# A fused retention and feed-forward kernel on one core: the result of batch 6 is stored in two halves instead of in one transfer

## The chip, the core and the metric

The kernel runs on one core of one Trainium2 chip. The metric is the device time in microseconds (us); the median of three runs before the change is 194.79 us (194.39 to 194.93). The engines are named as the profile names them: PE (TensorE), DVE (VectorE), ACT (ScalarE), POOL (GpSimd), and SP (SyncE), which here only issues transfers and waits. The transfers themselves are carried by 16 DMA engines that all queues share.

## The reference

The input x has 8 batches of 512 rows and 256 columns, in float32. Two layers follow each other, each added to its own input:

```
x = x + retention(layernorm(x))      # Wq, Wk, Wv, decaying state per head, group norm, Wo
x = x + clip(layernorm(x) @ sign(W).T * scale + bias, -100, 100)
```

In the first, `S = g * S + k v^T` and `y = S q` run over the 512 rows of a batch for each of 8 heads, the outputs are normalised per head over the batch, scaled, shifted and multiplied by Wo. The second is one 256 x 256 product with a matrix of signs. The output has the shape of x: each batch is 512 KB.

## The kernel before, in words

A batch is held as four tiles of 128 rows (tile t of 4) with 256 columns each. The order of work on every engine is written out by hand: each engine has small functions for steps, and a list of calls such as `store(3); store(4); ...` fixes their sequence. Engines are tied together only by semaphores. Batches are staggered, so that the projections of a later batch run beside the feed-forward step of an earlier one.

What the change touches is the very end. Batch 7 is the last one (`LAST` is 7). Batches 0 to 5 get their final sum on POOL (`add_x1`, which counts up `res_ok`). Batch 6 gets it on DVE, in two calls of `late_sum(half)` at L815 to L819, each of which adds two of the four tiles into `res[0]` and counts up `res_dve`. Batch 7 is finished tile by tile: `last_clip` on DVE (L899), then `last_sum` on POOL for tiles 0 and 2 (L1346, counts up `res_pool`) and on DVE for tiles 1 and 3 (L903, counts up `res_dve`), into `fl`. On DVE the order of these last steps is

```
late_sum(0); last_clip(0); late_sum(1); last_clip(1); last_clip(2); last_sum(1); last_clip(3); last_sum(3)
```

SP issues every store. One SP queue issues its transfers in the written order, and a wait holds back everything behind it. `store(b)` (L300 to L306) sends a whole batch of 512 KB; for batch 6 it first waits for both entries of `LATE_RES`, that is for both halves of the sum (L304, L305). `store_last(t)` (L308 to L310) sends one tile of batch 7, 128 KB, after its entry of `LAST_RES`. After the last issue SP waits until all stores have landed (L337, L338), and then all engines meet at the end of the program. A store counts up its semaphore by 16 when it has landed, one for each DMA engine; `stored[0]` counts even batches, `stored[1]` odd ones.

Of the kernel before, what the change touches and what calls it, by code (L numbers as in the profile page):

```python
# [14 lines left out]
B = 8  # L15
# [17 lines left out]
def build(nc, x, wq_n, wk_n, wv_n, wo_t, ffn_t, columns, ffn_rows, decay_q, decay_k, squares, out):  # L33
# [3 lines left out]
    out_v = out.rearrange("b (j p) c -> b p j c", p=P)  # L37
    halves = lambda w: w.rearrange("(k p) n -> p k n", p=P)

    with ExitStack() as ctx:  # L40
        def sb(name, shape, dt=F32):
            return ctx.enter_context(nc.sbuf_tensor(name, shape, dt))

        def sem(name):
            return ctx.enter_context(nc.semaphore(name))
# [113 lines left out]
        res = [sb(f"res{p}", [P, NT, D]) for p in range(2)]  # L159
# [23 lines left out]
        LAST = B - 1  # L183
# [7 lines left out]
        stored = [sem(f"stored{p}") for p in range(2)]  # L191
# [35 lines left out]
        rs2_ok, nb2_ok, bias_ok, res_ok = sem("rs2_ok"), sem("nb2_ok"), sem("bias_ok"), sem("res_ok")  # L227
# [18 lines left out]
        LATE_RES = [(res_dve, 1), (res_dve, 2)]  # L246
        LAST_RES = [(res_pool, 1), (res_dve, 3), (res_pool, 2), (res_dve, 4)]

        def need(eng, done, count):
            if count > 0:  # L250
                eng.wait_ge(done, count)
# [6 lines left out]
        def two(half):  # L258
            return slice(2 * half, 2 * half + 2)
# [11 lines left out]
        def _(sp):  # L271
# [4 lines left out]
            def load_x1(b):  # L276
                need(sp, res_ok, 2 * (b - 2))
                sp.dma_start(x1[b % 3][:, :, :], x_v[b]).then_inc(x1_in[b % 3], 16)

            def transpose_x(b):  # L280
                for done in (q_ps, k_ps, v_ps):
                    sp.wait_ge(done, 2 * b - 2)
                for part, done in enumerate((xh_sb, xl_sb)):
                    sp.wait_ge(done, b - 1)
                    sp.dma_start_transpose(xT[b % 2][:, part, :, :, :].rearrange("p j k t -> p (j k) t"),
                                           xt[:, part, :, :].rearrange("p j c -> p (j c)")).then_inc(xT_in[b % 2], 16)

            def transpose_x2(b):
                need(sp, ffn_ps, 2 * b)
                for part, done in enumerate((hi_sb, lo_sb)):  # L290
                    sp.wait_ge(done, b + 1)
                    sp.dma_start_transpose(x2T[:, part, :, :, :].rearrange("p j k t -> p (j k) t"),
                                           x2t[:, part, :, :].rearrange("p j c -> p (j c)")).then_inc(x2T_in, 16)
# [4 lines left out]
                sp.dma_start(bias_rows[:, :], bias_parts[0:1, :, :]).then_inc(bias_in, 16)  # L298

            def store(b):  # L300
                if b < LAST - 1:
                    sp.wait_ge(res_ok, 2 * b + 2)
                else:
                    for sum_ok in LATE_RES:  # L304
                        sp.wait_ge(*sum_ok)  # L305
                sp.dma_start(out_v[b], res[b % 2][:, :, :]).then_inc(stored[b % 2], 16)  # L306

            def store_last(t):  # L308
                sp.wait_ge(*LAST_RES[t])
                sp.dma_start(out_v[LAST][:, t, :], fl[:, t, :]).then_inc(stored[LAST % 2], 16)  # L310
# [21 lines left out]
            load_x(4); transpose_x(2); load_x(5); transpose_x(3); load_x(6); transpose_x(4); load_x(7)  # L332
            transpose_x(5); bias_to_rows(); transpose_x2(0); transpose_x2(1); transpose_x(6); load_x1(3)
            transpose_x2(2); load_x1(4); store(0); transpose_x(7); store(1); transpose_x2(3); store(2); load_x1(5)
            transpose_x2(4); load_x1(6); transpose_x2(5); load_x1(7); store(3); store(4); store(5); store(6)
            store_last(0); store_last(1); store_last(2); store_last(3)
            sp.wait_ge(stored[0], 16 * (B // 2))  # L337
            sp.wait_ge(stored[1], 16 * (B // 2 - 1 + NT))  # L338

        @block.tensor  # L340
# [1107 lines left out]
```

## Time and profile before

| what | value |
|---|---|
| median of three runs | 194.79 us (194.39 to 194.93) |
| the profiled execution's own time | 195.75 us |
| span of the profiled execution | 193.5 us |
| busy share of PE, DVE, ACT, POOL | 94%, 84%, 70%, 47% |
| stores of a whole batch | 7 of 512 KB, median 4.8 us from issue to landing |
| stores of a tile of batch 7 | 4 of 128 KB, median 2.6 us from issue to landing |

The profile is one execution. Its own time is 2.25 us above its span, and 0.96 us above the median of the runs; durations are read from it, and the difference that they give is then taken off the median. Times in the rows are microseconds from the start of the span. In the timeline a row of SP's queue is the time in which SP issues the transfer, not the time in which it runs. The DMA share is the mean busy share of the 16 DMA engines, so one engine alone is 0.06.

### The profile page before, as it was taken

Reading aid. Unit: us, or ns where it says so; the run is one execution under the profiler, and the core shown is the slowest. Engines: PE = TensorE matmul, PEld = TensorE weight load, DVE = VectorE, ACT = ScalarE, POOL = GpSimd, SP = SyncE. Lnnn points to the kernel's source line nnn. Section 1 sums busy time; section 2 is a strip of 40 time slices with the busy share of each in tenths; the row PEclk is TensorE's granted clock in tenths of the full one; section 3 lists DMA queues with packets and bytes.
Section 4 is the critical chain, followed back from the end, with each engine's and each line's share of the span. In section 5 each row is a group of like instructions: output and inputs, shape, how many; then the busy total and the mean of one; then the engine's idle time right before and its main releaser. Section 6 shows DMA issues by size and latency. Waiting matters only on the chain.

```text
span 193.5 us, 6871 instructions
## 1 busy us (share of the span) xinstructions
PE 181.1 (94%) x2680; PEld 131.7 (68%) x2680; DVE 163.2 (84%) x430; ACT 135.5 (70%) x338; POOL 91.3 (47%) x145
## 2 busy tenths in 40 slices
PE   7678999999999999999999999999999999889981
PEld 2335856848866876885888778588668878537670
DVE  1989997678899968797999877998998999768993
ACT  2358879789798797986577649974978368645550
POOL 3434325616707582220089548325563467455631
PEclk9999999999999999999999999999999999969998
DMA  6986091963217306052002860389526173284216
GB/s 191 349 275 217 9 323 62 160 162 58 98 31 100 108 2 114 3 63 49 3 3 54 113 167 0 59 208 231 109 54 202 38 94 112 47 217 173 70 42 219
DMA packets 40854, 22.20 MB, mean 115 GB/s; under 512 B 26099, under 2 KB 40182, under 8 KB 40822
## 3 DMA queue, kind: packets, MB, share of 16 engines
q1 hardware_dynamic: 40550, 21.51, 46.1%
q8 instruction: 21, 0.34, 0.7%
q10 hardware_dynamic: 272, 0.26, 0.4%
q14 instruction: 11, 0.09, 0.2%
HBM read 11.28 MB, written 4.19 MB: 80 GB/s over the span
## 4 chain that ended last, share of the span: by engine, by line
PE 74%; DVE 13%; DMA 4%; issue 3%; ACT 3%; POOL 1%; DVEq 0%; ACTq 0%; POOLq 0%
PE ps L369 20%; PE ps L386 9%; PE ps L410 9%; PE ps L500 8%; PE ps L443 6%; PE ps L514 5%; PE ps L451 4%; PE ps L397 3%; PE ps L424 2%; DMA x2T<-x2t 2%; PE ps L486 2%; PE ps L588 2%; DMA xs<-x 2%; DVE st L991 1%; PE ps L597 1%
## 5 line engine op out<-in xcount | busy, mean ns | idle before, releaser
L369 PE MATMUL ps<-xT,w16T 128*128 128x512 f16 x192 | 45.4, 379 | 1.2 <-ACT w16T L1223 0.8
L715 DVE TENSOR_TENSOR probs<-ps,sq 128x1024 f32<-128x1024 f32 x32 | 38.6, 1215 | 3.1 <-PE ps L410 2.9
L369 PEld LDWEIGHTS ps<-xT,w16T 128*128 128x128 f16 x192 | 17.5, 98 | 20.5 <-ACT w16T L1223 2.1
L386 PE MATMUL ps<-w16T,xT 128*128 128x256 f16 x192 | 23.3, 273 | 0.0
L1326 POOL TENSOR_TENSOR res<-f,x 128x512 f32<-128x512 f32 x12 | 16.6, 1390 | 12.2 <-DVE f L803 12.2
L1315 POOL TENSOR_TENSOR rs<-ve,neg_half 128x4 f32<-128x4 f32 x7 | 7.7, 1105 | 28.2 <-DVE ve L788 28.2
L386 PEld LDWEIGHTS ps<-w16T,xT 128*128 128x128 f16 x192 | 18.5, 98 | 3.2 <-issue 0.4
L1168 ACT ACTIVATE xn<-x,nb,rs 128x256 f32<-128x256 f32 x28 | 14.5, 590 | 7.2 <-POOL nb L1317 7.2
L410 PE MATMUL ps<-qT,kT 32*128 32x128 f32 x512 | 18.8, 283 | 0.7 <-DVE kT L704 0.7
L410 PEld LDWEIGHTS ps<-qT,kT 32*128 32x128 f32 x512 | 15.8, 186 | 4.3 <-issue 4.3
L1321 POOL TENSOR_TENSOR f<-f,rows_f 128x512 f32<-128x512 f32 x12 | 15.8, 1320 | 5.9 <-DVE f L798 5.9
L1161 ACT ACTIVATE unread<-x,nm 128x256 f32<-128x256 f32 x28 | 13.9, 500 | 4.4 <-DVE nm L783 4.3
L1295 POOL TENSOR_SCALAR xn<-xs,nm,rs 128x256 f32<-128x256 f32 x28 | 15.5, 564 | 2.8 <-DVE xt L682 2.2
L500 PE MATMUL ps<-wo,yh 128*128 128x256 f16 x112 | 16.8, 272 | 0.0
L443 PE MATMUL ps<-probs,v 128*32 128x128 f32 x480 | 16.2, 275 | 0.0
L1119 ACT COPY v<-ps 128x512 f32<-128x512 f32 x16 | 9.4, 586 | 8.5 <-PE ps L386 8.5
L443 PEld LDWEIGHTS ps<-probs,v 128*32 128x32 f32 x480 | 12.4, 109 | 3.2 <-issue 2.8
L1136 ACT COPY wide_state<-state 32x192 f32<-32x192 f32 x32 | 11.1, 347 | 4.7 <-DVE state L726 4.4
L774 DVE SCALAR_TENSOR_TENSOR x<-ps,out_scale,x 128x256 f32<-128x256 f32 x28 | 12.4, 479 | 1.1 <-PE ps L500 1.0
L514 PE MATMUL ps<-wsign,x2T 128*128 128x256 f16 x96 | 12.8, 282 | 0.2
L732 DVE BATCH_NORM_STATS2 gst<-y 128x6 f32<-128x256 f32 x28 | 10.5, 416 | 2.9 <-ACT y L1142 2.8
L1102 ACT ACTIVATE unread<-xs,nm 128x256 f32<-128x256 f32 x24 | 11.9, 498 | 0.8 <-POOL nm L1277 0.8
(168 smaller groups left out, 399.5 us busy)
## 6 DMA issues: line engine op xcount, KB each, us to landing
x<-x SPq DMA_DIRECT2D x8, 512.0 KB, 4.3
xs<-x SPq DMA_DIRECT2D x7, 512.0 KB, 3.4
res_out<-res SPq DMA_DIRECT2D x7, 512.0 KB, 4.8
dq<-decay_q SPq DMA_DIRECT2D x1, 512.0 KB, 5.8
dk<-decay_k SPq DMA_DIRECT2D x1, 512.0 KB, 7.7
res_out<-fl SPq DMA_DIRECT2D x4, 128.0 KB, 2.6
xs<-x ACTq DMA_DIRECT2D x1, 256.0 KB, 3.6
xs<-x SPq DMA_DIRECT2D x1, 256.0 KB, 3.2
```

The lines of the kernel that those rows point to most:

```text
L369: mm = pe.matmul(ps[:, n, :], w16T[m][:, pw, k, chunk(g)], xT[b % 2][:, px, :, k, :], start=(k == 0 and i == 0), stop=(k == KC - 1 and i = ...
L386: mm = pe.matmul(ps[:, n, j * D:(j + 1) * D], xT[b % 2][:, px, t, k, :], w16T[2][:, pw, k, :], start=(i == 0), stop=(i == 3 * KC - 1))
L410: mm = pe.matmul(ps[:, h, c % 2 * D + g * P:c % 2 * D + (g + 1) * P], kT[b % 2][rows, g, chunk(c)], qT[b % 2][rows, g, chunk(c)], start=Tr ...
L443: mm = pe.matmul(ps[h * DH:(h + 1) * DH, Y + pair, at:at + P], v[b % 2][:, c, g * P + h * DH:g * P + (h + 1) * DH], probs[c][:, h, g, :], ...
L500: mm = pe.matmul(ps[:, n, j * D:(j + 1) * D], (yh, yl)[py][:, k, chunk(t)], wo16[:, pw, k, :], start=(i == 0), stop=(i == 3 * KC - 1))
L514: mm = pe.matmul(ps[:, n, j * D:(j + 1) * D], x2T[:, part, t, k, :], wsign[:, k, :], start=(i == 0), stop=(i == 2 * KC - 1))
L715: dve.tensor_tensor(probs[c][:, :, :, :], ps[:, 0:HG, at:at + D].rearrange("p h (g t) -> p h g t", g=KC), causal.rearrange("p (a e t) -> p ...
L1161: act.activation(unread2[:, j, :], x1[b % 3][:, j, :], ACT.Square, bias=nm2[:, j:j + 1], accum_out=sqr2[:, j:j + 1]).then_inc(sqr2_ok, 1)
L1168: ins = act.activation(xn2[:, j, :], x1[b % 3][:, j, :], ACT.Identity, bias=nb2[:, j:j + 1], scale=rs2[:, j:j + 1])
L1295: ins = pool.tensor_scalar(xn[:, j, :], xs[b % 2][:, j, :], nm1[b % 2][:, j:j + 1], rs1[:, j:j + 1], ALU.add, ALU.mult)
L1321: pool.tensor_tensor(f[:, two(half), :], f[:, two(half), :], by_tile(1), ALU.add).then_inc(bias_ok, 1)
L1326: pool.tensor_tensor(res[b % 2][:, two(half), :], f[:, two(half), :], x1[b % 3][:, two(half), :], ALU.add).then_inc(res_ok, 1)
```

## The change

`store` loses its branch for batch 6. A new function `store_late(half)` waits for one half of the sum and sends two of the four tiles, 256 KB. It is called for both halves where `store(6)` stood. As `stored[0]` now receives one increment of 16 more, the final wait is raised by 16. Nothing is changed on PE, DVE, ACT and POOL.

```diff
             def store(b):
-                if b < LAST - 1:
-                    sp.wait_ge(res_ok, 2 * b + 2)
-                else:
-                    for sum_ok in LATE_RES:
-                        sp.wait_ge(*sum_ok)
+                sp.wait_ge(res_ok, 2 * b + 2)
                 sp.dma_start(out_v[b], res[b % 2][:, :, :]).then_inc(stored[b % 2], 16)
+
+            def store_late(half):
+
+                sp.wait_ge(*LATE_RES[half])
+                sp.dma_start(out_v[LAST - 1][:, two(half), :], res[0][:, two(half), :]).then_inc(stored[0], 16)
...
-            transpose_x2(4); load_x1(6); transpose_x2(5); load_x1(7); store(3); store(4); store(5); store(6)
+            transpose_x2(4); load_x1(6); transpose_x2(5); load_x1(7); store(3); store(4); store(5); store_late(0); store_late(1)
             store_last(0); store_last(1); store_last(2); store_last(3)
-            sp.wait_ge(stored[0], 16 * (B // 2))
+            sp.wait_ge(stored[0], 16 * (B // 2 + 1))
             sp.wait_ge(stored[1], 16 * (B // 2 - 1 + NT))
```

On SP's queue, the end of the program before; `res0` is the buffer of batch 6, `res1` that of batches 3 and 5, `fl` holds batch 7, and the shapes are partitions x tiles x columns:

```order
L306 DMA res_out<-res1 128x4x256 [waits res_ok]
L306 DMA res_out<-res0 128x4x256 [waits res_dve]
L310 DMA res_out<-fl 128x256 [waits res_pool]
L310 DMA res_out<-fl 128x256 [waits res_dve]
L310 DMA res_out<-fl 128x256 [waits res_pool]
L310 DMA res_out<-fl 128x256 [waits res_dve]
L40 UNCONDITIONAL_BRANCH [waits stored1,stored0]
```

The same place of SP's queue after the change:

```order
L302 DMA res_out<-res1 128x4x256 [waits res_ok]
L307 DMA res_out<-res0 128x2x256 [waits res_dve] x2
L311 DMA res_out<-fl 128x256 [waits res_pool]
L311 DMA res_out<-fl 128x256 [waits res_dve]
L311 DMA res_out<-fl 128x256 [waits res_pool]
L311 DMA res_out<-fl 128x256 [waits res_dve]
L40 UNCONDITIONAL_BRANCH [waits stored1,stored0]
```

One issue of four tiles has become two issues of two tiles, each with a wait of its own; the four stores of batch 7 stand behind them in the same order as before.

## Rows read from the trace of the kernel before

**Rows 1.** Page: span; transfers (KB each, median us to landing).

```profile
span 193.5 us, 6871 instructions
...
res_out<-fl SPq DMA_DIRECT2D x4, 128.0 KB, 2.6
```

**Rows 2.** Waits of SP's queue, 186 to 193.5 us: us in total, times, longest.

```profile
SPq L305 <- DVE res L818: 5.7, 1, 5.7
SPq L338 <- DMA res_out<-fl: 2.0, 1, 2.0
```

**Rows 3.** Chain of waits, 188 to 194 us: start, length, what.

```profile
187.86 1.52 PE ps L588 x7
...
189.87 0.43 DVE fl L903
```

**Rows 4.** DVE and POOL timeline, 186.3 to 190.5 us: start, length.

```profile
186.37 0.69 DVE L818 TENSOR_TENSOR res<-f,x 128x512 f32<-128x512 f32 x1
...
187.30 0.68 DVE L818 TENSOR_TENSOR res<-f,x 128x512 f32<-128x512 f32 x1
...
189.87 0.43 DVE L903 TENSOR_TENSOR fl<-fl,x 128x256 f32<-128x256 f32 x1
...
189.05 0.83 POOL L1346 TENSOR_TENSOR fl<-fl,x 128x256 f32<-128x256 f32 x1 [0.48 <-DVE fl L899]
```

**Rows 5.** Timeline of SP's queue, one issue each: start, length of the issue.

```profile
181.94 0.37 SPq L306 DMA_DIRECT2D res_out<-res  x1
...
188.08 0.37 SPq L306 DMA_DIRECT2D res_out<-res  x1
188.90 0.34 SPq L310 DMA_DIRECT2D res_out<-fl  x1
189.33 0.66 SPq L310 DMA_DIRECT2D res_out<-fl  x1
190.04 0.45 SPq L310 DMA_DIRECT2D res_out<-fl  x1
190.54 0.45 SPq L310 DMA_DIRECT2D res_out<-fl  x1
```

**Rows 6.** Source line 306: landing of the store issued at 181.94 us.

```profile
DMA to landing us min/median/max: 2.9/2.9/2.9
```

**Rows 7.** Source line 310: landing of the store issued at 190.54 us.

```profile
DMA to landing us min/median/max: 2.5/2.5/2.5
```

**Rows 8.** Windows: stretch, busy time by engine, clock, DMA share, GB/s.

```profile
182.70:182.85 0.15, 0.15 (x4) 0.14 (x2) 0.15 (x1) 0.00 (x0) 0.04 (x1) 1.00 0.08 27
182.85:182.95 0.10, 0.10 (x3) 0.09 (x2) 0.10 (x3) 0.00 (x0) 0.00 (x0) 1.00 0.70 236
...
184.40:184.50 0.10, 0.10 (x2) 0.10 (x2) 0.10 (x1) 0.00 (x0) 0.10 (x1) 1.00 0.13 31
...
188.08:188.95 0.87, 0.87 (x5) 0.76 (x5) 0.65 (x3) 0.00 (x0) 0.49 (x1) 1.00 0.00 0
...
189.00:192.00 3.00, 0.37 (x2) 0.00 (x0) 1.15 (x3) 0.00 (x0) 0.83 (x1) 0.95 1.03 341
192.00:192.10 0.10, 0.00 (x0) 0.00 (x0) 0.00 (x0) 0.00 (x0) 0.00 (x0) 0.50 0.61 195
...
192.20:192.55 0.35, 0.00 (x0) 0.00 (x0) 0.00 (x0) 0.00 (x0) 0.00 (x0) 0.50 0.07 23
192.55:193.02 0.47, 0.00 (x0) 0.00 (x0) 0.00 (x0) 0.00 (x0) 0.00 (x0) 0.50 0.00 0
```

**Rows 9.** DMA queues in 190.70 to 190.72 us: packets, MB, share of 16 engines.

```profile
q14 instruction: 1, 0.01, 98.1%
```

**Rows 10.** Source line 306, first three stores; a slow issue early.

```profile
L306 SPq DMA_DIRECT2D res_out<-res x3: 372/516/722, 127.3 to 145.8; - x3
...
4.81 0.89 SPq L321 DMA_DIRECT2D sq<-squares  x1
```

## The prediction, made before the changed kernel was run

> **What bounds the kernel now.** I read from the end backwards, because the change sits in the last 6 us. The reader is to look first at the page's span, 193.5 us [rows 1], and then at the waits of SP's queue. Two of them matter. SP waits 5.7 us for the second half of batch 6's sum, with the whole 512 KB store behind that wait, and at the very end 2.0 us for the last store of batch 7 to land [rows 2]. The chain of waits is read third: it runs over the last matmuls of PE and ends with DVE's last sum, which starts at 189.87 and takes 0.43, so all computing is over at 190.30 [rows 3]. The span ends 3.2 us later. So there is a tail with no compute in it, and the question is what sets its length.
>
> The timeline of SP and the windows say it. The last four stores are issued at 188.90, 189.33, 190.04 and 190.54, behind the 512 KB store at 188.08 [rows 5]. The last lands 2.5 us after its issue, at 190.54 + 2.5 = 193.04 [rows 7]; from there to the span's end, 0.46 us, the engines only meet. In the windows the DMA engines move nothing from 188.08 to 188.95, then work at a share of 1.03 and 341 GB/s from 189.0 to 192.0 without a gap, and drop to 0.61 between 192.0 and 192.1 [rows 8]. A gapless 3 us is a queue: 512 KB plus four times 128 KB, 1.05 MB, divided by 341 GB/s is 3.07 us, which is the stretch from 188.98 to 192.05. The transfers set that stretch, not the moment at which the last tile was ready.
>
> One more thing is in those windows. From 192.20 to 192.55 the share is 0.07 at 23 GB/s, and after 192.55 it is zero [rows 8]. A sixteenth is 0.0625, and 341/16 is 21 GB/s: one of the 16 engines is still working through its part alone, about 0.45 us after the others. At 190.70 the trace has a packet of another kind among the data, an instruction transfer on queue 14 that occupies one engine [rows 9]. I take it, as an inference, for what put that engine behind. A store has landed only when its slowest engine has.
>
> **What a store costs when nothing is ahead of it.** The store issued at 181.94 met an empty queue. Its first packets show near 182.85, 0.9 us after the issue; only a remnant is left in 184.40 to 184.50 [rows 5, 8]; it landed 2.9 us after the issue [rows 6]. Its 524,288 bytes at 341 GB/s are 1.54 us. So a store alone costs 2.9 - 1.54 = 1.36 us that don't depend on its size (0.9 ahead of the data, about 0.45 behind them) and its bytes. For 128 KB that makes 1.36 + 0.385 = 1.75 us. The last store took 2.5. The difference, 0.75 us, is what the queue ahead of it cost: about 0.3 us of waiting for earlier data (its data could have been out at 190.54 + 0.9 + 0.38 = 191.82, the bulk ended at 192.06) and 0.45 us of the late engine.
>
> **The change part by part.** The change removes one issue of 512 KB at 188.08 and adds two of 256 KB; bytes and sizes of packets stay, and so does all work on PE, DVE, ACT and POOL.
>
> First half. Its sum starts at 186.37 and takes 0.69, so it is done at 187.06 [rows 4]. SP has nothing before it since 182.31 (181.94 + 0.37) and would issue about 0.1 us later, as it does now after the second half (187.30 + 0.68 = 187.98, issue at 188.08) [rows 4, 5]: at 187.16, for 0.37 us, done at 187.53. That extra issue ends 0.55 us before the next one; it costs nothing, covered by SP's own waiting. Its data run from 188.06, for 262,144 bytes / 341 GB/s = 0.77 us, to 188.83, in a stretch where the DMA engines are idle now.
>
> Second half. Issued at 188.08 as before, data from 188.98 to 189.75. Now it is 256 KB that stand ahead of batch 7 at this point and not 512 KB, 0.77 us less.
>
> The four tiles, with the issue times left as they are: data of the first cannot come before 188.90 + 0.9 = 189.80 and run to 190.18; the second 190.23 to 190.61; the third 190.94 to 191.32; the fourth 191.44 to 191.82. Each now finds the queue empty, and gaps of 0.33 and 0.12 us appear. So the whole 0.77 us can't be won: from here the issue of the last store decides. It lands at 190.54 + 1.75 = 192.29, against 193.04: 0.75 us earlier.
>
> The late engine. If the instruction packet comes at 190.70 again, it now hits an engine that is idle until 190.94. A hold of at most 0.45 us lasts to 191.15, the third tile's part ends there at 191.53, the fourth's at 191.91, 0.09 us late. Landing at 192.29 to 192.38, a gain of 0.66 to 0.75. If instead it falls behind 191.3, the full 0.45 us stays and the gain is 0.30.
>
> The issues themselves. Those at 189.33 and 190.04 to 190.54 take 0.66 and 0.45 us, and the last starts right behind the third, though its sum was ready at 190.30 [rows 4, 5]. The first, after a pause, takes 0.34. If a shorter queue shortens them, the third could follow POOL's sum at 189.88 (189.05 + 0.83), the last one would be issued at about 190.40, and 0.15 more is won; if the added outstanding store lengthens them, see below. I take zero, since the issue just ahead of the last one took 0.45, between the 0.37 of a lone store and the median of 0.516 of three others [rows 5, 10], and bound it by 0.15 won and, from the other side, by the longest rows.
>
> The extra half megabyte moving under the last matmuls: between 188.06 and 188.83 transfers now run beside PE, DVE and POOL. The nearest rows are the windows around 182.85 to 184.40, where the same traffic runs and PE stays busy [rows 8]; I cost it at zero, with 0.1 us as the upper bound from the POOL addition at 189.05, whose 0.83 us is the only one there that I can't place [rows 4].
>
> Sum: -0.7 us (between 0.66 and 0.75), inside a tail that all of the change lies in. The profiled execution took 195.75 us, 2.25 above its span; the changed one should take 195.05, with a span of 192.8. Taken off the median of the runs, 194.79 - 0.7 = 194.1.
>
> A rule that speaks against it: the Trainium skill, "DMA: Bandwidth & Descriptors", section "Rules for kernel authors", advises to coalesce many small transfers into one large one, as each brings a fixed part of its own. By this trace that part is 1.36 us [rows 5, 6, 8], and on the path it would make 195.5 of the sum; it is the last rival below. The row that decides is the tail itself: five stores are issued and landed in 193.04 - 188.08 = 4.96 us, less than five fixed parts of 1.36 (6.8 us) even without any bytes, so fixed parts overlap here.
>
> **The rivals.**
>
> The late engine is no part of the gain. Either the instruction packet falls into the last two stores again, or ordinary executions mostly don't have it and the profiled one was unlucky. Then only the queueing of 0.3 us and perhaps the 0.15 of issues go: 194.35 to 194.5, centre 194.4. For it: one packet in one execution is thin evidence, and the profiled execution is 0.96 us above the median. Against it: instruction transfers come with the program and not with chance.
>
> The 2.5 us belong to a small store by itself. All four of 128 KB took a median of 2.6 us [rows 1]; were that their own price, queue or not, the last would land at 193.04 again and nothing would change: 194.8. Against it: 512 KB landed in 2.9 alone, so 128 KB in 2.5 would leave 384 KB only 0.4 us, three times the rate of the windows.
>
> Slower: SP's issues get longer with one more store outstanding. Issues of stores have taken 0.72 us, and one at the start 0.89 [rows 10]. From 188.90 on three issues and their steps of 0.05 us stand ahead of the last. It starts to lose time when the last is issued after 193.04 - 1.75 = 191.29, which is (191.29 - 188.90) / 3 = 0.80 us for each step where 0.55 is seen. At 0.94 each it is issued at 191.72, lands at 193.47, and the kernel takes 195.2. For it: rows 5 and 10 show issues that stretch when several stand close together. Against it: the stores outstanding are smaller, and the first half has landed near 189.3, before the second tile is issued.
>
> Slower, the fixed part of the added store not overlapped: the second half's data would wait until the first half has landed, and everything behind is late by one fixed part of 1.36 us, 194.1 + 1.36 = 195.5. The five stores in 4.96 us exclude it almost wholly. It is what the rule of the Trainium skill named above comes to here.
>
> **How the numbers follow.** Forecast, the tail shorter by 0.7 us, 194.1: 0.50. Late engine not gained, 194.4: 0.33. Own price of small stores, 194.8: 0.11. Longer issues, 195.2: 0.05. Fixed part on the path, 195.5: 0.01. What a measurement of this kernel can tell from no change is about 0.3%, 0.58 us, so the forecast stands only 0.1 us on the far side of that line: I give 0.42 of its 0.50 to faster, and 0.03 of the second case. Faster 0.45, slower 0.06, the same 0.49. The range goes from 193.8 (0.15 us of shorter issues and a low median) to 194.85, which takes in the second and third cases.
>
> **What would show it.** In the profile of the changed kernel: SP issues one store of 256 KB near 187.2 and one near 188.1, the four tiles at unchanged times (steps of the issues); DMA share near 1 from about 188.06, and gaps after 190.6 (the queue is gone); the last store lands 1.75 us after its issue and not 2.5 (the heart of it); no lone engine at 0.06 after the bulk (late engine); DVE's last sum still ends near 190.3 (no contention). A landing of 2.5 us with gaps ahead of it would refute the forecast; a share of 1 up to 192 would mean that the first half was not sent early; a last issue later than 191.3 is the slower case.

## The result, and the profile after

The changed kernel takes 193.83 us (median of 12 runs, 193.39 to 195.19), the kernel before 194.84 us beside it (12 runs, 194.23 to 196.35). The ratio is 0.9944, with a 95% interval of 0.9918 to 0.997: faster by 0.56%, 1.0 us between the medians. The forecast was 194.1 us and its range held the time, but it gave no measurable change the largest chance (0.49), and that was wrong. The profiled execution took 194.89 us with a span of 192.7 us; both are 0.8 to 0.9 us less than before. But the mean clock granted to TensorE was 0.987 in the profile before and 1.00 in this one, so the whole spans are not a fair pair, and the stretches at the end are read instead.

The page of the changed kernel, span and stores (KB each, median us from issue to landing), to be held against [rows 1]:

```profile
span 192.7 us, 6871 instructions
...
res_out<-res SPq DMA_DIRECT2D x2, 256.0 KB, 2.4
res_out<-fl SPq DMA_DIRECT2D x4, 128.0 KB, 2.0
```

Its timeline, each issue of SP (start, length), DVE's second half of batch 6's sum, its last sum, and the addition on POOL, to be held against [rows 4, 5]:

```profile
187.10 0.37 SPq L307 DMA_DIRECT2D res_out<-res  x1
188.04 0.37 SPq L307 DMA_DIRECT2D res_out<-res  x1
188.86 0.34 SPq L311 DMA_DIRECT2D res_out<-fl  x1
189.35 0.34 SPq L311 DMA_DIRECT2D res_out<-fl  x1
189.94 0.33 SPq L311 DMA_DIRECT2D res_out<-fl  x1
190.34 0.41 SPq L311 DMA_DIRECT2D res_out<-fl  x1
...
187.33 0.68 DVE L819 TENSOR_TENSOR res<-f,x 128x512 f32<-128x512 f32 x1
189.89 0.42 DVE L904 TENSOR_TENSOR fl<-fl,x 128x256 f32<-128x256 f32 x1
189.07 0.83 POOL L1347 TENSOR_TENSOR fl<-fl,x 128x256 f32<-128x256 f32 x1 [0.48 <-DVE fl L900]
```

The first half leaves at 187.10. DVE's last sum ends at 189.89 + 0.42 = 190.31, where it was 190.30. That the two agree so closely is chance, as the experiments will show; what can be compared is the stretch from the end of batch 6's sum to there, 2.3 us in both (187.98 to 190.30, now 188.01 to 190.31). But the last store is issued at 190.34, where it was 190.54, and it lands 1.8 us later, where it was 2.5 [rows 7]. SP's issues after the first tile take 0.34 and 0.33, where they took 0.66 and 0.45.

The windows of the same kernel (stretch, busy time by engine, clock, DMA share, GB/s), to be held against [rows 8]:

```profile
188.00:188.80 0.80, 0.80 (x5) 0.69 (x4) 0.57 (x3) 0.08 (x1) 0.59 (x1) 1.00 0.97 317
188.90:190.00 1.10, 0.49 (x3) 0.09 (x1) 0.96 (x4) 0.00 (x0) 0.83 (x1) 1.00 0.97 320
190.00:190.20 0.20, 0.00 (x0) 0.00 (x0) 0.20 (x1) 0.00 (x0) 0.00 (x0) 1.00 0.65 205
190.60:190.80 0.20, 0.00 (x0) 0.00 (x0) 0.00 (x0) 0.00 (x0) 0.00 (x0) 1.00 0.27 82
...
191.20:191.30 0.10, 0.00 (x0) 0.00 (x0) 0.00 (x0) 0.00 (x0) 0.00 (x0) 1.00 0.42 123
...
191.80:192.18 0.38, 0.00 (x0) 0.00 (x0) 0.00 (x0) 0.00 (x0) 0.00 (x0) 1.00 0.00 0
```

Nothing that is transferred has disappeared; 256 KB of it have moved: the engines are busy from 188.0, when they had been idle, and from 190 on there are dips to 0.65, 0.27 and 0.42. That is a queue that has run empty. Nothing moves after 191.80, and there is no stretch at 0.07 with one engine left.

One number makes the traces comparable, and the experiments are read by it: the tail, from the end of DVE's last sum to the end of the span. It was 193.50 - 190.29 = 3.21 us before and is 192.66 - 190.31 = 2.35 us now (read from the traces, right to about 0.01 us; the page rounds the span to 192.7). It has three parts: how late the last store is issued after the sum (0.25, now 0.03), how long it takes to land (2.48, now 1.84), and the meeting of the engines (0.48 in both). The tail became 0.86 us shorter: 0.22 of it are the issue, 0.64 the landing.

### The profile page after: what moved, and what is told of

Its sections match the earlier page's. It is cut to its first block, busy times and chain, and to the rows that moved or that the text cites. A ratio compares the mean times of both kernels' runs of the same rounds, so it can differ in the third digit from the quotient of the medians.

```text
span 192.7 us, 6871 instructions
## 1 busy us (share of the span) xinstructions
PE 180.1 (93%) x2680; PEld 131.2 (68%) x2680; DVE 163.2 (85%) x430; ACT 135.4 (70%) x338; POOL 91.7 (48%) x145
## 4 chain that ended last, share of the span: by engine, by line
PE 64%; DVE 15%; DMA 9%; ACT 4%; issue 3%; POOL 1%; SPq 1%; DVEq 0%; ACTq 0%; POOLq 0%
PE ps L370 17%; PE ps L501 8%; PE ps L411 8%; PE ps L387 8%; PE ps L444 5%; DMA x2T<-x2t 5%; PE ps L515 4%; PE ps L452 3%; PE ps L398 3%; DMA xT<-xt 2%; PE ps L425 2%; PE ps L589 2%; DMA xs<-x 2%; PE ps L487 2%; DVE st L992 1%
## 5 line engine op out<-in xcount | busy, mean ns | idle before, releaser
L515 PE MATMUL ps<-wsign,x2T 128*128 128x256 f16 x96 | 12.1, 273 | 1.4 <-DMA x2T<-x2t 1.4
```

The lines of the kernel that those rows point to most:

```text
L515: mm = pe.matmul(ps[:, n, j * D:(j + 1) * D], x2T[:, part, t, k, :], wsign[:, k, :], start=(i == 0), stop=(i == 2 * KC - 1))
```

## The experiments

All of these are worked out in the same way from one profile each, in us. An "instruction packet" is a transfer of 8 KB that the profile lists as `q14 instruction` and not with the data, as in [rows 9]. Each trace has one that stays 2.4 to 2.7 us ahead of the end of DVE's last sum, and one behind it that moves from kernel to kernel; "packet" is the start of the moving one, relative to the end of DVE's last sum. "None" means that no such packet comes in the tail.

| kernel | last sum ends | issue late | landing | tail | packet |
|---|---|---|---|---|---|
| before | 190.29 | 0.25 | 2.48 | 3.21 | +0.42 |
| before, again (e5) | 188.51 | 0.23 | 2.48 | 3.19 | +0.41 |
| changed | 190.31 | 0.03 | 1.84 | 2.35 | -0.41 |
| changed, again (e1) | 188.99 | 0.03 | 1.84 | 2.35 | -0.41 |
| two halves, both late (e2) | 190.45 | 0.43 | 2.25 | 3.16 | +0.37 |
| four quarters (e3) | 189.44 | 0.99 | 1.83 | 3.30 | -0.79 |
| batch 6 not stored (e4) | 189.22 | 0.22 | 1.91 | 2.61 | +0.56 |
| batch 7 in one store (e6) | 190.16 | 0.09 | 2.92 | 3.48 | -0.46 |
| before, tiles from ACT (e7) | 189.04 | 0.16 | 2.56 | 3.22 | +0.42 |
| quarters, tiles from ACT (e8) | 189.23 | 0.03 | 2.31 | 2.82 | -0.95 |
| changed, tiles from ACT (e9) | 190.69 | 0.03 | 1.83 | 2.37 | -0.44 |
| before, batch 5 in halves (e10) | 189.27 | 0.65 | 2.03 | 3.16 | -0.89 |
| changed, batch 5 not stored (e11) | 189.30 | 0.03 | 1.84 | 2.35 | -0.15 |
| changed, batch 5 in halves (e12) | 188.50 | 0.03 | 1.80 | 2.31 | -1.36 |
| before, 8 more waits (e13, e17) | 189.24, 189.88 | 0.23 | 1.98 | 2.69, 2.70 | none |
| before, 24 more waits (e14) | 189.19 | 0.23 | 1.99 | 2.70 | none |
| changed, 8 more waits (e15, e18) | 189.08, 190.46 | 0.03 | 1.79, 1.80 | 2.30, 2.31 | none |
| changed, 24 more waits (e16) | 190.83 | 0.03 | 1.79 | 2.29 | none |

The column of the last sum is a result too. The end of the last sum differs by 2.3 us between executions, also between two of one kernel (190.29 and 188.51), while the tail repeats within 0.02 us wherever a kernel was profiled twice. Most of the wandering goes with the clock that TensorE was granted, as the last pair of runs will show. What precedes the tail is the same code everywhere except for the few waits or stores named.

**Is it the time at which the first half leaves, or the splitting?** The first run repeats the changed kernel.

> The changed kernel again, as the measure for the others. Theory (the first half's data leave before batch 7 needs the DMA engines, so the last store meets an empty queue): last store issued 2.0 to 2.05 us after DVE's last clip starts or near 190.35, landing 1.8 us later, ratio to before 0.995 to 0.997 (0.6 to 1.0 us less). Rival (part of the 1.01 us between the medians was spread between runs): 0.8 us or less, since the two profiled spans differ by 0.8.

Measured: 0.9961 (0.9927 to 0.9994), tail 2.35 us. The second keeps the two transfers and takes the early departure away:

```diff
-                sp.wait_ge(*LATE_RES[half])
+                sp.wait_ge(*LATE_RES[1])
```

> Batch 6 is still stored in two transfers of 256 KB, but both wait for the second half of its sum, so that nothing leaves early. Theory (it is the 0.94 us by which the first half leaves earlier that pays): the DMA engines are busy without a gap from about 189 to 192, the last store lands 2.3 to 2.5 us after its issue, and the time is that of before, within 0.3 us. Rival (splitting alone pays, smaller transfers): the time is that of the changed kernel, 0.8 to 1.0 us less than before. Second question, the length of the issues behind a full queue: if they stretch with the bytes outstanding, the second tile's issue takes 0.66 us again.

Measured: 1.0004 (0.9977 to 1.003), tail 3.16 us. Its issues of SP (start, length):

```profile
188.17 0.37 SPq L307 DMA_DIRECT2D res_out<-res  x1
188.58 0.47 SPq L307 DMA_DIRECT2D res_out<-res  x1
189.50 0.34 SPq L311 DMA_DIRECT2D res_out<-fl  x1
189.90 0.44 SPq L311 DMA_DIRECT2D res_out<-fl  x1
...
190.88 0.53 SPq L311 DMA_DIRECT2D res_out<-fl  x1
```

Two of its windows, columns as above:

```profile
189.10:191.70 2.60, 0.43 (x2) 0.02 (x1) 1.21 (x4) 0.00 (x0) 0.83 (x1) 0.98 1.03 341
...
192.40:192.75 0.35, 0.00 (x0) 0.00 (x0) 0.00 (x0) 0.00 (x0) 0.00 (x0) 0.50 0.07 23
```

The gapless 341 GB/s is back, and so is the lone engine at 0.07. Splitting alone pays nothing; that the first half leaves 0.94 us earlier is what pays. Two things change with it, though: the queue of data, and the packet, which stands at +0.37 here and at -0.41 in the changed kernel, with the same number of instructions on SP. They are taken apart further down. The second tile's issue took 0.44 here, where 0.66 was expected if issues stretch with the bytes sent; but the first came 0.77 us after its sum, so the second fell later into the queue, and the four together were later than before, not earlier.

**What would be won without any store of batch 6?** The store is left out, so half of the last megabyte is not written:

```diff
-            transpose_x2(4); load_x1(6); transpose_x2(5); load_x1(7); store(3); store(4); store(5); store_late(0); store_late(1)
+            transpose_x2(4); load_x1(6); transpose_x2(5); load_x1(7); store(3); store(4); store(5)
...
-            sp.wait_ge(stored[0], 16 * (B // 2 + 1))
+            sp.wait_ge(stored[0], 16 * (B // 2 - 1))
```

> Leaves out the store of batch 6 altogether, so its output is not written. Upper bound of what any handling of that store can give. Theory (the changed kernel has already removed the whole queue ahead of the last tile): the same time as the changed kernel, within 0.2 us, last landing again 1.8 us after its issue. Rival (256 KB in two pieces still hold the last store back): 0.3 us or more faster than the changed kernel.

Measured: 0.9977 (0.9952 to 1.0002), tail 2.61 us, which is worse than the changed kernel's 2.35, so both expectations fell by the tail. The medians don't show it: 194.41 us here, 194.51 for the changed kernel beside it. With less to move, nothing queued and the same compute ahead, the last two issues were late (start, length):

```profile
189.06 0.33 SPq L311 DMA_DIRECT2D res_out<-fl  x1
189.44 0.42 SPq L311 DMA_DIRECT2D res_out<-fl  x1
```

The window ahead of the third shows the DMA engines idle:

```profile
188.90:189.05 0.15, 0.00 (x0) 0.00 (x0) 0.15 (x1) 0.00 (x0) 0.00 (x0) 1.00 0.00 0
```

The third tile's sum was signalled at 188.83, its issue started at 189.06. So an issue can be late for a reason that is no queue of data. And the packet, 0.56 us behind the last sum here, fell among the last stores.

**How far can the splitting go?** Batch 6 in four quarters:

```diff
-            def store_late(half):
-                sp.wait_ge(*LATE_RES[half])
-                sp.dma_start(out_v[LAST - 1][:, two(half), :], res[0][:, two(half), :]).then_inc(stored[0], 16)
+            def store_late(t):
+                sp.wait_ge(*LATE_RES[t // 2])
+                sp.dma_start(out_v[LAST - 1][:, t, :], res[0][:, t, :]).then_inc(stored[0], 16)
...
-            transpose_x2(4); load_x1(6); transpose_x2(5); load_x1(7); store(3); store(4); store(5); store_late(0); store_late(1)
+            transpose_x2(4); load_x1(6); transpose_x2(5); load_x1(7); store(3); store(4); store(5); store_late(0); store_late(1); store_late(2); store_late(3)
...
-            sp.wait_ge(stored[0], 16 * (B // 2 + 1))
+            sp.wait_ge(stored[0], 16 * (B // 2 + 3))
```

> Batch 6 is stored in four transfers of 128 KB, two after each half of the sum: two issues more than the changed kernel. Theory (issues and fixed parts overlap, and the queue is empty anyway when the last tile is ready): the same time as the changed kernel, within 0.2 us; the four issues end near 188.9, just before the first tile's. Rival (each added transfer brings a price of its own): slower than the changed kernel by 0.2 us or more, seen as later issues of the four tiles of batch 7.

Measured: 0.999 (0.9956 to 1.0025), tail 3.30 us. The whole gain is lost, and all of it to SP's issues (start, length):

```profile
186.22 0.34 SPq L307 DMA_DIRECT2D res_out<-res  x1
186.61 0.87 SPq L307 DMA_DIRECT2D res_out<-res  x1
187.94 0.33 SPq L307 DMA_DIRECT2D res_out<-res  x1
188.32 0.42 SPq L307 DMA_DIRECT2D res_out<-res  x1
188.79 0.62 SPq L311 DMA_DIRECT2D res_out<-fl  x1
189.46 0.43 SPq L311 DMA_DIRECT2D res_out<-fl  x1
...
190.43 0.45 SPq L311 DMA_DIRECT2D res_out<-fl  x1
```

Eight issues take 4.7 us, one of them 0.87 and one 0.62, and the last starts 0.99 us after its sum; it then lands in 1.8 us like that of the changed kernel. This is the slower rival of the prediction (longer issues), with a price of 0.95 us of tail (3.30 against 2.35), at two issues more than the change makes. The theory of this run missed. The kernel as a whole was not slower than before because it kept the 0.65 us of the shorter landing.

**What does a store cost alone?** All of batch 7 in one transfer after the last sum:

```diff
-            store_last(0); store_last(1); store_last(2); store_last(3)
+            for sum_ok in LAST_RES:
+                sp.wait_ge(*sum_ok)
+            sp.dma_start(out_v[LAST], fl[:, :, :]).then_inc(stored[1], 16)
...
-            sp.wait_ge(stored[1], 16 * (B // 2 - 1 + NT))
+            sp.wait_ge(stored[1], 16 * (B // 2))
```

> From the changed kernel: batch 7 is stored in one transfer of 512 KB after its last sum, instead of four of 128 KB. Theory (a store costs 1.36 us plus its bytes at 341 GB/s when nothing is ahead of it): issued right after the last sum it lands 2.9 us later, tail 2.9 + 0.5 = 3.4 us, 1.05 us more than the changed kernel and 0.2 more than before. Rival (a small store has a price of 2.5 us of its own, and many small ones cost more than one large): tail 3.0 or less.

Measured: 1.0027 (1.0 to 1.0054), tail 3.48 us, landing 2.92 us, 2.9 on the page's line:

```profile
res_out<-fl SPq DMA_DIRECT2D x1, 512.0 KB, 2.9
```

512 KB land in 2.92, 128 KB in 1.84; the difference of 1.08 us is 393,216 bytes at 364 GB/s. Size and what stands in the queue make the price of a store, and there is none of 2.5 us for a small one as such. The second rival is out.

**Is it the queue of SP or the data?** The kernel before, with the tiles of batch 7 issued by ACT's queue:

```diff
-            store_last(0); store_last(1); store_last(2); store_last(3)
...
+            for t in range(NT):
+                act.wait_ge(*LAST_RES[t])
+                act.dma_start(out_v[LAST][:, t, :], fl[:, t, :]).then_inc(stored[LAST % 2], 16)
```

> From the kernel before: batch 6 in one transfer on SP's queue as before, but the four tiles of batch 7 are issued by ACT's queue. It parts the data queue from the length of SP's issues. Theory 1 (the 512 KB of data still in the engines set the end): the DMA engines are again busy without a gap until 192.05 and the tail stays at 2.8 to 3.2 us. Theory 2 (late issues on SP set it): the last store is issued within 0.1 us of its sum and lands 1.8 us later, tail 2.35.

Measured: 1.0014 (0.9981 to 1.0048), tail 3.22 us. The four issues on ACT's queue (start, length):

```profile
187.35 0.35 ACTq L1272 DMA_DIRECT2D res_out<-fl  x1
188.08 0.58 ACTq L1272 DMA_DIRECT2D res_out<-fl  x1
188.70 0.46 ACTq L1272 DMA_DIRECT2D res_out<-fl  x1
189.20 0.47 ACTq L1272 DMA_DIRECT2D res_out<-fl  x1
```

Two of its windows:

```profile
187.80:190.75 2.95, 0.32 (x2) 0.00 (x0) 1.10 (x3) 0.00 (x0) 0.83 (x1) 1.00 1.03 342
190.90:191.25 0.35, 0.00 (x0) 0.00 (x0) 0.00 (x0) 0.00 (x0) 0.00 (x0) 1.00 0.07 23
```

The issues stretch on ACT's queue as they did on SP's (0.58, 0.46, 0.47 against 0.66, 0.45, 0.45), although ACT's queue held nothing else. And 341 GB/s without a gap set the end. Theory 1 held: with 512 KB under way, the tail does not depend on the queue that issues (3.22 against 3.21 us), and the lengths of the issues hardly do.

The kernel with four quarters gets the same edit:

> From the kernel with batch 6 in four quarters, whose tail was 3.30 us with the last store issued 0.98 us after its sum: the four tiles of batch 7 are issued by ACT's queue instead of SP's. Theory (each queue issues its transfers one after the other, about 0.5 us each, and SP's eight were too many in a row): the last tile is issued within 0.1 us of its sum and the tail is back at 2.35 to 2.45 us. Rival (what is limited is shared by both queues, or is the number of transfers under way): the issues stretch on ACT too and the tail stays above 2.9.

Measured: 0.9999 (0.9965 to 1.0032), tail 2.82 us. The last tile was issued 0.03 us after its sum, so the row of eight issues on one queue was what made the quarters late. The landing took 2.31 us, as one engine again finished alone:

```profile
191.00:191.30 0.30, 0.00 (x0) 0.00 (x0) 0.00 (x0) 0.00 (x0) 0.00 (x0) 1.00 0.05 17
```

The expected 2.35 to 2.45 us of tail were missed by that. The packet stood at -0.95 here, so one ahead of the last sum can cost too. The same edit in the changed kernel:

> From the changed kernel: the four tiles of batch 7 are issued by ACT's queue, which is idle by then. A candidate to beat it: the first tile's issue, 0.25 us after POOL's sum on SP, can follow it at once. Theory (only the last store decides, and it already follows its sum within 0.03 us): no gain, tail 2.35 to 2.4 us if the instruction packet does not fall behind the last issue, 2.6 to 2.85 if it does, as it did in the last kernel that issued from ACT. Rival (parting the queues helps): tail 2.3 or less.

Measured: 0.9958 (0.9927 to 0.9989), tail 2.37 us. Nothing more is won: the last issue was punctual already.

**Is the lone engine chance?**

> The kernel before, unchanged, for a second profile and for the spread of the runs. Measured in the trace is the tail, from the end of DVE's last sum to the end of the span: 3.21 us before, 2.35 in the changed kernel. Theory (the tail is set by the stores, so it repeats, while what precedes it varies by over 1 us from run to run): tail 3.0 to 3.3 us, ratio 1.000 within 0.3%. On the lone DMA engine: if it belongs to the program, the bulk again ends some 0.45 us before the last packet; if it was chance, the tail is near 2.8.

Measured: 1.000 (0.9963 to 1.0036), tail 3.19 us, packet and issues at the same places within 0.02 us, lone engine again. It belongs to the program. Three kernels then moved SP's stream of instructions upstream of the tail. First, batch 5 of the kernel before in two halves, far ahead of the tail:

```diff
+            def store_halves(b):
+                for half in range(2):
+                    sp.wait_ge(res_ok, 2 * b + half + 1)
+                    sp.dma_start(out_v[b][:, two(half), :], res[b % 2][:, two(half), :]).then_inc(stored[b % 2], 16)
...
-            transpose_x2(4); load_x1(6); transpose_x2(5); load_x1(7); store(3); store(4); store(5); store(6)
+            transpose_x2(4); load_x1(6); transpose_x2(5); load_x1(7); store(3); store(4); store_halves(5); store(6)
...
-            sp.wait_ge(stored[1], 16 * (B // 2 - 1 + NT))
+            sp.wait_ge(stored[1], 16 * (B // 2 + NT))
```

> From the kernel before: batch 5 is stored in two halves instead of one transfer, 6 us ahead of the tail; batch 6 stays one transfer. This adds one issue to SP's stream of instructions, as the change does, and leaves the 1 MB at the end as it is. Theory (the instruction packet comes where SP's stream stands, and it is what makes one DMA engine late): it moves from 0.4 us after the last sum to about 0.4 us before it, but since the queue has no gaps that engine stays behind all the same: lone engine still there, tail 3.1 to 3.25. Rival (its place alone pays): tail 2.8.

Measured: 194.65 us in one run, tail 3.16 us. The packet moved as expected, but the lone engine was gone, which I had not expected, and the tail stayed long for another reason: SP issued batch 6's store 0.50 us after its sum and then took 0.95 us over one issue (start, length):

```profile
187.46 0.37 SPq L306 DMA_DIRECT2D res_out<-res  x1
...
188.43 0.95 SPq L315 DMA_DIRECT2D res_out<-fl  x1
```

Its windows, with the bulk and what follows it:

```profile
188.40:191.40 3.00, 0.00 (x0) 0.00 (x0) 0.84 (x2) 0.00 (x0) 0.46 (x1) 1.00 1.03 341
191.50:191.90 0.40, 0.00 (x0) 0.00 (x0) 0.00 (x0) 0.00 (x0) 0.00 (x0) 1.00 0.01 3
```

From the issue of batch 6's store to the last landing it took 4.49 us (187.46 to 191.95), where the kernel before takes 4.94 (188.08 to 193.02): 0.45 us is what the lone engine cost, by the one profile of e10.

Second, the changed kernel without batch 5's store:

```diff
-            transpose_x2(4); load_x1(6); transpose_x2(5); load_x1(7); store(3); store(4); store(5); store_late(0); store_late(1)
+            transpose_x2(4); load_x1(6); transpose_x2(5); load_x1(7); store(3); store(4); store_late(0); store_late(1)
...
-            sp.wait_ge(stored[1], 16 * (B // 2 - 1 + NT))
+            sp.wait_ge(stored[1], 16 * (B // 2 - 2 + NT))
```

> Leaves out the store of batch 5, so that part of the output is not written. From the changed kernel, one issue less in SP's stream, 6 us ahead of the tail, in which nothing is changed. Theory (the instruction packet comes where SP's stream stands): it falls about 0.4 us behind the last sum, as in the kernel before, makes one engine late and the tail 2.6 us instead of 2.35, with the last issue within 0.05 us of its sum. Rival (the packet keeps its place, and the 2.61 us tail without batch 6's store had another cause): tail 2.35.

Measured: 193.88 us in one run, tail 2.35 us, packet only 0.26 us later, at -0.15. My theory missed: one issue less moved the packet by a third of the distance and not behind the last issue.

Third, the changed kernel with `store_halves(5)` in place of `store(5)`:

> From the changed kernel: batch 5 too is stored in two halves, one issue more in SP's stream, 6 us ahead of the tail. Theory (the packet moves with the stream): it comes about 1 us or more before the last sum, where a late engine can catch up in the gaps, and the tail stays at 2.35 us. Rival (each added issue costs): tail 2.5 or more.

Measured: 193.03 us in one run, tail 2.31 us, packet at -1.36, as the theory had it.

Against the changed kernel's -0.41, leaving issues out made the packet later (-0.15 in e11, +0.56 in e4), and adding some made it earlier (-0.79 in e3, -1.36 in e12), though not in proportion; e2 adds that with the same instructions it comes later when SP is held up. The packet goes with the place in SP's stream and with the time at which SP reaches it.

**The separation that counts.** Eight waits that are long fulfilled, ahead of `store(3)`, move SP's stream and nothing else (the page counts them as 4 instructions, and 24 as 12):

```diff
-            transpose_x2(4); load_x1(6); transpose_x2(5); load_x1(7); store(3); store(4); store(5); store(6)
+            transpose_x2(4); load_x1(6); transpose_x2(5); load_x1(7)
+            for _ in range(8):
+                sp.wait_ge(first_x_in, 16)
+            store(3); store(4); store(5); store(6)
```

> From the kernel before: SP's stream has 8 fulfilled waits more, ahead of the store of batch 3. Theory (position in the stream): the lateness of the last issue changes, from 0.25 us to anything from 0.03 to 0.65, and the instruction packet leaves its place 0.4 us behind the last sum. Rival (the data queued ahead stretch the issues): last issue again 0.23 to 0.25 us late, landing 2.48 us later, tail 3.2.

> From the kernel before, 24 fulfilled waits instead of 8. Theory (position): the instruction packet of the tail comes before batch 7's stores or not at all, no lone engine, landing 2.0 to 2.1 us after the last issue, and so a tail of 2.75 if that issue is punctual. Rival (queued data): the same as with 8, tail 3.2.

Measured: tails of 2.69 and 2.70 us. The kernel before has a tail shorter by 0.5 us, with no transfer and no sum changed. The DMA queues of e13 from 189 to 192 us (packets, MB, share) have one line only, where an instruction packet would stand as queue 14:

```profile
q1 hardware_dynamic: 746, 0.68, 69.1%
```

The packet has not gone. In the kernel before there is none around 175 us; in e13 it stands there, and the queues from 175.40 to 175.42 us show it:

```profile
q14 instruction: 1, 0.01, 96.6%
```

In e14 it comes at 173.49. That is 14 and 16 us ahead of the last sum.

The issues of its tiles (start, length):

```profile
187.55 0.39 SPq L310 DMA_DIRECT2D res_out<-fl  x1
188.28 0.65 SPq L310 DMA_DIRECT2D res_out<-fl  x1
188.97 0.46 SPq L310 DMA_DIRECT2D res_out<-fl  x1
189.47 0.44 SPq L310 DMA_DIRECT2D res_out<-fl  x1
```

And its windows:

```profile
188.00:191.00 3.00, 0.32 (x2) 0.00 (x0) 1.10 (x3) 0.00 (x0) 0.83 (x1) 1.00 1.03 341
...
191.15:191.40 0.25, 0.00 (x0) 0.00 (x0) 0.00 (x0) 0.00 (x0) 0.00 (x0) 1.00 0.00 0
```

Queue 14 is missing from the tail, the lone engine with it (0.00 after 191.15). But the second tile's issue still takes 0.65, the others 0.46 and 0.44, and the last is still 0.23 us late. So the theory of the position was right for the packet and the landing and wrong for the issues, whose lengths stayed as they were. The same in the changed kernel:

> From the changed kernel, 8 fulfilled waits more ahead of the store of batch 3. Theory (position): the first tile's issue, 0.25 us behind its sum, changes its lateness, the packet comes earlier; as the queue is empty for the last tile the tail stays 2.3 to 2.4 us unless a stall falls on the last issue, which would make it up to 2.6. Rival (queued data): nothing changes, 2.35.

> From the changed kernel, 24 fulfilled waits. Theory (position): as with 8, tail 2.3 to 2.4 us, with the packet ahead of the tail. Rival (queued data): nothing changes in any issue, tail 2.35.

Measured: tails of 2.30 and 2.29 us. The first tile's issue became punctual, the last one already was, and the missing packet is worth 0.05 us (landing 1.79 against 1.84); that an engine which is held up catches up in a gap is the reading of it. The issues of the tiles in e15 (start, length):

```profile
187.39 0.34 SPq L311 DMA_DIRECT2D res_out<-fl  x1
...
188.71 0.33 SPq L311 DMA_DIRECT2D res_out<-fl  x1
189.12 0.41 SPq L311 DMA_DIRECT2D res_out<-fl  x1
```

Held against e13, which also has the waits and no packet, this is the comparison in which only the change itself differs, the packet being out of both: the second tile's issue took 0.34 us and not 0.65, the last one was 0.03 us late and not 0.23. So the data queued ahead do stretch these issues.

Both with 8 waits were then timed beside each other.

> The kernel before with 8 fulfilled waits more in SP's stream, now timed. Theory (the packet costs the kernel before 0.5 us in every run): ratio 0.9974, between 0.996 and 0.999, tail 2.70 us again. Rival (the packet hurts only the profiled executions): ratio 1.000.

> The changed kernel with 8 fulfilled waits more, timed beside the other. Theory: tail 2.30 us, 0.9 us less than the kernel before and 0.4 less than that with 8 waits: ratio 0.9953. Rival (the packet hurts only profiled executions): 0.4 us less than before, ratio 0.998.

Measured: 0.9994 (0.9962 to 1.0026) and 0.9973 (0.9944 to 1.0001), tails 2.70 and 2.31 us. The tails repeat. The ratios alone don't decide, since the first interval holds the theory's 0.9974 and the rival's 1.000 alike, and the second 0.9953 and 0.998; the 12 runs of the last kernel are spread over 1.9 us (193.52 to 195.42), twice what is to be measured.

The spread has a cause that the traces show. In five of the profiles (before, e2, e9, e16, e18) the clock granted to TensorE was 0.50, that is 1.2 GHz, from about 171.2 to 174.6 us; in the others it stayed at 1.00, 2.4 GHz, there. The window 171.30 to 174.50 us in the kernel before, then in e1:

```profile
171.30:174.50 3.20, 3.20 (x12) 1.52 (x11) 1.41 (x9) 2.18 (x7) 1.91 (x3) 0.50 0.88 273
171.30:174.50 3.20, 3.20 (x24) 2.15 (x22) 2.38 (x14) 2.04 (x7) 2.08 (x4) 1.00 0.81 234
```

The same 3.20 us hold 12 matmuls in the first and 24 in the second. From 165 to 171.2 us it had been busy for 4.66 and 4.71 us, so what it did just before does not tell the two apart. The last sum ended at 190.29 to 190.83 in the five, and at 188.50 to 189.88 in thirteen of the other fifteen (190.16 in e6 and 190.31 in the changed kernel I can't place). All this lies far ahead of what the edits touch. So the runs can be sorted by their mean granted clock, which falls into two groups, 0.991 or less and 0.994 or more, and compared within each (median in us, number of runs):

| kernel | clock 0.994 or more | clock 0.991 or less |
|---|---|---|
| before | 194.62 (16) | 196.13 (7) |
| before, 8 more waits (e17) | 194.21 (7) | 195.71 (5) |
| changed, 8 more waits (e18) | 193.67 (5) | 195.00 (7) |

The waits alone gain 0.41 and 0.42 us, and with the change it is 0.95 and 1.13. Taken over both groups, as a weighted mean of the differences, that is 0.35 us (95% interval, by drawing the runs of each group again, 0.15 to 0.56) and 0.95 us (0.81 to 1.09). The tails give 0.5 and 0.9. The rivals' 0 and 0.4 us lie outside: the packet costs ordinary executions too. The sorting was thought of after the results, but it uses nothing but each run's clock. In the same way e1, the changed kernel, comes out 0.91 us below the kernel before (0.67 to 1.15), and e9 0.75 us (0.45 to 1.04).

## Why the prediction came out as it did

- **The tail is a queue of data.** Right. With both halves late it is there, with the first half early it has gaps. But the 0.3 us that the last store was said to wait for earlier data were 0.19 (landing 1.98 in e13, 1.79 in e15, both without the packet).
- **The extra issue costs nothing.** Right for one: it ended at 187.47, 0.57 us ahead of the next. With two more the price would have been 0.95 us.
- **No contention.** Right: from the end of batch 6's sum to the end of the last one, in which the first half's data now move, it is 2.3 us in both, and the addition on POOL took 0.83 in both.
- **1.75 us for a store of 128 KB on an empty queue.** 1.84 us. Of the 0.09 us too little, 0.05 are the packet (1.79 without it, e15), and the rest is rounding in the 2.9 us (2.92 in e6) and what I can't place.
- **Landing 0.66 to 0.75 us sooner.** 0.64 us.
- **Issues, taken as zero and bounded by 0.15 won.** This is the step that failed. They gave 0.22 us, more than the bound. I had read the third issue as bound by the issue ahead, which was right, but then let the lengths stand as they were; the data queued ahead made them (0.65 in e13 against 0.34 in e15 for the second tile), and the change sends half of these data away early. Term by term the forecast of 0.7 us lacked 0.22 and was 0.06 too high, which makes the 0.86 us that the traces show.
- **The late engine: 0.45 us, gained if the packet keeps its time.** The size was right (0.5 us between e5 and e13, 0.45 in e10). The place was not: I had it come at the same time and be absorbed by a gap of 0.33 us. Relative to the last sum it came 0.83 us earlier (-0.41 against +0.42), ahead of the data of the last two stores, since SP reached its place sooner. So this part of the gain came out right by luck: the mechanism that was to bring it is not the one that did. I had also counted it to a third of the chances as something that would not be gained. It is in both profiles of the kernel before, and the times sorted by clock show it in the others; and it is over half of what the change gave: of 0.86 us, 0.40 are the queue (2.70 to 2.30 us, without packet in both), and 0.46 that the kernel before has a packet that costs 0.5 us where the changed one has one that costs 0.05.
- **The fixed part of the added store on the path, 1.36 us.** No run with two halves shows it: the changed kernel's tail is shorter by 0.86 us, not longer. At four quarters the gain is used up by issues. The Trainium skill, "DMA: Bandwidth & Descriptors", section "Rules for kernel authors", advises to coalesce many small transfers into one large one; the two halves go against that advice (tail 2.35 us) and the four quarters bear it out (3.30 us).
- **The chances.** With the sum 0.1 us on the far side of the line of 0.58 us I gave the same 0.49 and faster 0.45. With the 0.22 us of the issues the sum would have been 0.9 us and the line clear. The medians moved by 1.0 us; the 0.15 us between that and the traces is within the spread of the runs. In three later comparisons the same kernel or one with the same tail read 0.9961, 0.9958 and 0.9973, and sorted by clock they gave 0.91, 0.75 and 0.95 us less. I hold 0.86 us, 0.44%, for the size of the change, which is inside the first interval and inside those of the sorted times.

Two things stay open. What makes an issue late with idle DMA engines (0.23 us for the third tile without batch 6's store, 0.50 for batch 6's own store in e10, 0.87 for the second quarter) was seen and not settled. In the kernel before, the changed one, e2, e3, e4 and e10 an issue that was signalled and free to go started 0.2 to 0.5 us late, and the packet followed 0.7 to 1.8 us after it; in the six profiles with the added waits, where the packet has left the tail, none was late in this way. That points to the same place in SP's stream, but in e12 the packet is near and no issue was late, and no run isolates it. The lengths of 0.87 and 0.95 us of single issues are open as well. And why TensorE was granted half its clock for 3.4 us in some executions and not in others was not looked into.

## What to carry to other kernels

At the end of a program, send data in the stretch in which the DMA engines are idle: here it shortened the last landing and the issues ahead of it too. It paid until the issues of one queue, 0.45 to 0.5 us each when close together, reached the last result. Look for a DMA engine that finishes alone; an instruction packet in a full queue cost as much here as the queue itself. Where the runs vary by more than the change, compare the stretch of the trace that the change can touch, and compare times only between runs that were granted the same clock.

## What the hardware showed that I had not expected

- An issue on a queue took longer with data queued, whichever queue issued: 0.33 to 0.35 us with little ahead, 0.58 to 0.66 for the second tile with 512 KB under way, on SP and on ACT alike (e7, and e13 against e15). It is no fixed price of those bytes: with the first tile late, the second took 0.44 (e2).
- One instruction packet of 8 KB on one of 16 DMA engines cost 0.5 us of tail when it fell into a full queue ahead of a last store, and 0.05 when there were gaps (e13, e15).
- Eight waits that are already fulfilled made the tail of the kernel before 0.5 us shorter, only by where they shifted that packet: to 175.40 us, far ahead of the tail.
- SP issued stores 0.2 to 0.5 us after they were signalled ready in e4 and e10, with idle DMA engines and nothing in the profile to wait for.
- A stretch of 3.4 us at half the TensorE clock, in some executions of a kernel and not in others, separates its runs by about 1.5 us (194.62 and 196.13 for the kernel before).
